# A two-layer interaction network: drains split between ScalarE and VectorE, and a tenth tile multiplied in two parts

## The edit

Each drain becomes one ReLU over all 1024 columns by ScalarE and one `tensor_reduce` over the 64 columns of each sample by VectorE. What waited for the drain of layer 2 now waits for VectorE's sum; what used `x1` waits for ScalarE's ReLU alone. Tile 13 is split too: ScalarE rounds it, GpSimd forms its rest, and TensorE does a part pass where the whole pass was and a rest pass near the end. ScalarE drains layer 2 before `copy_xa(t, 1)` instead of after it.

```diff
-PARTS = (0, 2, 4, 6, 8, 10, 12, 15, 14)
+PARTS = (0, 2, 4, 6, 8, 10, 12, 13, 15, 14)
-RESTS_POOL = (0, 2, 4, 6, 8, 10, 12, 14)
+RESTS_POOL = (0, 2, 4, 6, 8, 10, 12, 13, 14)
...
                 form_rest(t, 12)
+                form_rest(t, 13)
                 form_rest(t, 14)
...
                 else:
+                    sp.wait_ge(s_z1, U)
                     sp.dma_start(z1[0:(CTX - 1) * HSTEP + 1:HSTEP], ctxT).then_inc(s_ctx, 16)
...
+            def sum1(u):
+                dve.wait_ge(s_x1, u + 1)
+                nc.vector.tensor_reduce(z1[:, u * UB:(u + 1) * UB], x1[:].rearrange("p (b d) -> p b d", d=D),
+                                        AXIS.X, ALU.add).then_inc(s_z1, 1)
+
+            def sum2(u):
+                dve.wait_ge(s_relu2, u + 1)
+                nc.vector.tensor_reduce(z2[:, u * UB:(u + 1) * UB], x2_ps[:].rearrange("p (b d) -> p b d", d=D),
+                                        AXIS.X, ALU.add).then_inc(s_x2, 1)
+
...
             layer1(1)
+            sum1(0)
...
                 if 1 <= t < U - 1:
                     split_far(t + 1)
+                if t >= 1:
+                    sum2(t - 1)
                 products2(t, 2)
                 products2(t, 3)
                 products2(t, 4)
                 products2(t, 5)
                 products2(t, 6)
+                if t + 1 < U:
+                    sum1(t + 1)
                 products2(t, 7)
                 form_rest(t, 15)
+            sum2(U - 1)
...
-            def drain1(u, samples):
+            def drain1(u):
                 act.wait_ge(s_mult1, (u + 1) * len(MULT1))
                 if u >= 1:
+                    act.wait_ge(s_z1, u)
                     for i in range(A_ARR):
                         act.wait_ge(s_xa[i], u * 16)
-                ps = x1_ps if u else first_ps
-                for b in samples:
-                    cols = slice(b * D, (b + 1) * D)
-                    last = nc.scalar.activation(x1[:, cols], ps[:, cols], ACT.Relu, bias=b1_sb[:],
-                                                accum_out=z1[:, u * UB + b:u * UB + b + 1])
-                if UB - 1 in samples:
-                    last.then_inc(s_x1, 1)
-
-            def drain2(u, samples):
+                nc.scalar.activation(x1[:], (x1_ps if u else first_ps)[:], ACT.Relu, bias=b1_sb[:]).then_inc(s_x1, 1)
+
+            def drain2(u):
                 act.wait_ge(s_mult2, (u + 1) * len(MULTS))
-                for b in samples:
-                    cols = slice(b * D, (b + 1) * D)
-                    last = nc.scalar.activation(x2_ps[:, cols], x2_ps[:, cols], ACT.Relu, bias=b2_sb[:],
-                                                accum_out=z2[:, u * UB + b:u * UB + b + 1])
-                if UB - 1 in samples:
-                    last.then_inc(s_x2, 1)
+                nc.scalar.activation(x2_ps[:], x2_ps[:], ACT.Relu, bias=b2_sb[:]).then_inc(s_relu2, 1)
...
                 if 1 <= t < U - 1:
                     round_far(t + 1)
+                if t >= 1:
+                    drain2(t - 1)
                 copy_xa(t, 1)
-                if t >= 1:
-                    drain2(t - 1, range(UB))
                 round_part(t, 2)
                 round_part(t, 4)
                 round_part(t, 6)
                 if t + 1 < U:
-                    drain1(t + 1, range(UB))
+                    drain1(t + 1)
                 round_part(t, 8)
                 round_part(t, 10)
                 round_part(t, 12)
+                round_part(t, 13)
                 round_part(t, 15)
...
-                whole(u, 13)
+                part_pass(u, 13)
                 part_pass(u, 12)
                 rest_pass(u, 10)
                 part_pass(u, 15)
                 part_pass(u, 14)
                 rest_pass(u, 12)
+                rest_pass(u, 13)
                 rest_pass(u, 15)
                 rest_pass(u, 14)
```

More of the change, by code:

```diff
@@ L6 @@
 ALU = mybir.AluOpType
+AXIS = mybir.AxisListType
 ACT = mybir.ActivationFunctionType
@@ L34 @@
 PAIRS = (0, 1, 2, 3, 4, 5, 6, 7)
-PARTS = (0, 2, 4, 6, 8, 10, 12, 15, 14)
+PARTS = (0, 2, 4, 6, 8, 10, 12, 13, 15, 14)
 RESTS_DVE = (15,)
-RESTS_POOL = (0, 2, 4, 6, 8, 10, 12, 14)
+RESTS_POOL = (0, 2, 4, 6, 8, 10, 12, 13, 14)
 RESTS_ADD = ()
-MULTS = (("whole", 1), ("part", 0), ("whole", 3), ("part", 2), ("rest", 0), ("whole", 5), ("part", 4), ("rest", 2), ("whole", 7), ("part", 6), ("rest", 4), ("whole", 9), ("part", 8), ("rest", 6), ("whole", 11), ("part", 10), ("rest", 8), ("whole", 13), ("part", 12), ("rest", 10), ("part", 15), ("part", 14), ("rest", 12), ("rest", 15), ("rest", 14))
+MULTS = (("whole", 1), ("part", 0), ("whole", 3), ("part", 2), ("rest", 0), ("whole", 5), ("part", 4), ("rest", 2), ("whole", 7), ("part", 6), ("rest", 4), ("whole", 9), ("part", 8), ("rest", 6), ("whole", 11), ("part", 10), ("rest", 8), ("part", 13), ("part", 12), ("rest", 10), ("part", 15), ("part", 14), ("rest", 12), ("rest", 13), ("rest", 15), ("rest", 14))
 WHOLE = tuple(q for q in range(T2) if q not in PARTS)
@@ L150, in build @@
         s_mult1, s_mult2 = sem("s_mult1"), sem("s_mult2")
-        s_x1, s_x2 = sem("s_x1"), sem("s_x2")
+        s_x1, s_z1 = sem("s_x1"), sem("s_z1")
+        s_relu2, s_x2 = sem("s_relu2"), sem("s_x2")
         s_top1, s_t1, s_top2, s_t2 = sem("s_top1"), sem("s_t1"), sem("s_top2"), sem("s_t2")
@@ L521, in _ @@
             copy_same(1)
-            drain1(0, range(UB))
+            drain1(0)
             act.wait_ge(s_x1, 1)
@@ L549, in _ @@
             act.wait_ge(s_head, 16 * HEAD_LOADS)
-            drain2(U - 1, range(UB))
+            drain2(U - 1)
             relu_top1(0)
@@ L672, in _ @@
             pe.wait_ge(s_ctx, 16)
-            pe.wait_ge(s_x1, U)
+            pe.wait_ge(s_z1, U)
             pe.wait_ge(s_pair2, half2(U - 1, 0))
```

## What the kernel has to compute

```python
def _cin_layer(h, h0, W, b):
    Wr = W.reshape(W.shape[0], Hn, Mn)
    x = jnp.einsum('bhd,bmd,ohm->bod', h, h0, Wr) + b[None, :, None]
    return jax.nn.relu(x)
e = jnp.stack([tbl_f[ids[:, f]] for f in range(32)], axis=1)    # (512, 32, 64)
x1 = _cin_layer(e, e, W1, b1)                                  # (512, 128, 64)
x2 = _cin_layer(x1[:, :64], e, W2, b2)                         # (512, 128, 64)
z = jnp.sum(jnp.concatenate([x1[:, 64:], x2], axis=1), axis=-1)
h = jnp.concatenate([z, dense_ctx], axis=1)
h = jnp.maximum(h @ W_top1 + b_top1, 0.0)
h = jnp.maximum(h @ W_top2 + b_top2, 0.0)
y = h @ W_top3
```

## Baseline

| what | value |
|---|---|
| time, median of 3 runs | 1092.1 us (1091.86 to 1092.76) |
| the profiled execution: its time, its span | 1093.59 us, 1091.8 us |
| granted TensorE clock, mean | 0.991 of full speed |
| TensorE (PE) busy | 1051.1 us, 96% |
| VectorE (DVE) busy | 850.6 us, 78% |
| ScalarE (ACT) busy | 712.5 us, 65% |
| GpSimd (POOL) busy | 731.0 us, 67% |
| chain that ended last | PE 95%, DMA 2%, POOL 1% |
| layer 2's drain, L482: activations, accumulator reads | 150.0 us, 124.8 us for 512 each |
| layer 1's drain, L473: activations, accumulator reads | 146.7 us, 121.2 us for 496 each |
| ScalarE copy of 128x1024 from `xa`, L457 | mean 1019 ns |
| GpSimd's rest, L216 | mean 2380 ns |

### One profiled run, no edit

One profiled execution on the slowest core, in us unless ns is written; L12 is line 12 of the kernel. 1 busy time (PEld: TensorE's weight loads), 2 busy tenths in 40 slices (PEclk: granted clock), 3 DMA queues, 4 the chain that ended last, 5 costly groups with the idle time before them and its releaser, 6 DMA issues.

```text
span 1091.8 us, 11847 instructions
## 1 busy us (share of the span) xinstructions
PE 1051.1 (96%) x3272; PEld 607.9 (56%) x3272; DVE 850.6 (78%) x426; ACT 712.5 (65%) x2477; POOL 731.0 (67%) x389
## 2 busy tenths in 40 slices
PE   2599999999999999999999999999999999999989
PEld 1265555556555555655555565555565555556545
DVE  3588888888888888888888888888888888888740
ACT  0466777766676766677676667777666777766643
POOL 6267676767767666766766676776677676756660
PEclk9799999999999999999999999999999999999989
DMA  7866555566645566655556665555676555566200
GB/s 226 319 239 241 175 186 184 204 246 241 224 170 187 183 223 246 236 210 173 186 188 237 245 236 192 179 187 191 246 246 233 176 185 183 207 231 232 78 1 1
DMA packets 76647, 217.57 MB, mean 199 GB/s; under 512 B 11923, under 2 KB 20372, under 8 KB 76580
## 3 DMA queue, kind: packets, MB, share of 16 engines
q1 hardware_dynamic: 71124, 210.12, 53.6%
q0 software_dynamic: 4096, 4.20, 1.6%
q10 hardware_dynamic: 1360, 2.49, 0.6%
HBM read 174.82 MB, written 8.39 MB: 168 GB/s over the span
## 4 chain that ended last, share of the span: by engine, by line
PE 95%; DMA 2%; POOL 1%; ACTq 0%; ACT 0%; issue 0%; DVE 0%; SPq 0%; DVEq 0%
PE x_ps L560 93%; DMA x_sides<-rows 1%; PE x_ps L567 1%; PE x_ps L651 1%; POOL gathered L209 1%; DMA gathered<-in_table,idx 0%; ACT x_ps L482 0%; ACTq L511 0%; PE xa_ps L640 0%; PE xa_ps L639 0%; DVE feat L339 0%; DMA offs_sb<-in_offs 0%; PE x_ps L659 0%; ACTq L503 0%; DVE feat_x L351 0%
## 5 line engine op out<-in xcount | busy, mean ns | idle before, releaser
L216 POOL TENSOR_TENSOR rest_pool<-feat,part 128x1024 fp32r<-128x1024 f32 x256 | 606.2, 2380 | 295.5 <-ACT part L444 262.6
L381 DVE TENSOR_TENSOR feat<-xa_ps,roll 128x2048 f32<-128x2048 f32 x256 | 582.1, 2284 | 146.5 <-PE x_ps L560 146.5
L560 PE MATMUL x_ps<-feat,w_sb 128*128 128x512 f32 x1392 | 646.8, 598 | 17.0 <-DVE feat L339 12.1
L444 ACT ACTIVATE part<-feat 128x1024 fp32r<-128x1024 f32 x288 | 305.9, 1087 | 260.4 <-DVE feat L381 260.4
L560 PEld LDWEIGHTS x_ps<-feat,w_sb 128*128 128x128 f32 x1392 | 262.0, 190 | 258.6 <-issue 221.4
L560 PE MATMUL x_ps<-part,w_part 128*128 128x512 f32 x576 | 271.5, 552 | 0.0
L560 PE MATMUL x_ps<-part,w_rest 128*128 128x512 f32 x576 | 180.4, 394 | 0.0
L560 PEld LDWEIGHTS x_ps<-part,w_part 128*128 128x128 f32 x576 | 109.4, 190 | 113.4 <-issue 107.5
L482 ACT ACTIVATE x_ps<-x_ps,b_sb 128x64 f32<-128x64 f32 x512 | 150.0, 323 | 34.2 <-PE x_ps L560 34.2
L560 PE MATMUL x_ps<-rest_pool,w_part 128*128 128x512 f32 x512 | 160.3, 394 | 0.0
L209 POOL DMA_INDIRECT gathered<-in_table,idx x128 | 124.2, 970 | 34.6 <-issue 30.2
(11 more groups left out here) (36 smaller groups left out, 145.9 us busy)
## 6 DMA issues: line engine op xcount, KB each, us to landing
roll<-rows SPq DMA_DIRECT2D x256, 512.0 KB, 8.0
xa<-x SPq DMA_DIRECT2D x62, 512.0 KB, 5.4
same<-rows SPq DMA_DIRECT2D x32, 512.0 KB, 4.2
x_sides<-rows SPq DMA_DIRECT2D x120, 128.0 KB, 5.4
rows<-gathered SPq DMA_DIRECT2D x61, 128.0 KB, 1.8
gathered<-in_table,idx POOLq DMA_INDIRECT x128, 3.8
x_sides<-rows ACTq DMA_DIRECT2D x8, 128.0 KB, 6.3
xa<-x ACTq DMA_DIRECT2D x2, 512.0 KB, 7.9
```

What stands on the lines that cost most here:

```text
L216: nc.gpsimd.tensor_tensor(rest_pool[:, nth(u, RESTS_POOL, q) % REST_POOL_RING, :], feat2[:, feat_slot(u, q), :], part[:, part_slot(u, q), ...
L381: nc.vector.tensor_tensor(feat2[:, slot:slot + 2, :], xa_ps[:, i].unsqueeze(1).to_broadcast([P, 2, N]), roll[:, u % BS, j:j + 2, :], ALU.m ...
L444: nc.scalar.activation(part[:, slot:slot + len(tiles), :], feat2[:, feat:feat + len(tiles), :], ACT.Copy).then_inc(s_part, len(tiles))
L560: last = nc.tensor.matmul(ps[:, c * BANK:(c + 1) * BANK], w, x[:, c * BANK:(c + 1) * BANK], start=start, stop=stop)
```

## Forecast, written ahead of the run

The prediction took TensorE to bound the kernel, at about 32.05 us a unit. From 1092.1 us it took 9.8 for tile 13 and 1.8 for the last unit's drain, giving 1080.5 us, range 1078.3 to 1086.

## Timing with the edit

The kernel now needs 4.9% more time.

The changed kernel took 1145.86 us (median; 1144.33 to 1147.34) against 1091.98 us: ratio 1.0493, 95% interval 1.048 to 1.0505. It is 4.9% slower.

The account below looks back on a forecast made before the run.

Parts of the forecast that it names:

- The step that failed: VectorE in the loop: far split ends at 529.0, the second sum near 530.3, before TensorE wants the bank; drains gain nothing.
- fits its waits: GpSimd in the loop: tile 13's extra rest, 2.4 us, was to fit into time GpSimd spends waiting.
- A smaller slip: TensorE after layer 1: it wants the drained bank only at about 531.9, the second sum ending near 530.3.
- The rival that it named: VectorE in the loop: sums slower beside GpSimd make it the limit, about 32.3 us a unit, near 1098 us; slower 0.05.
- Tile 13 saves 0.31 us a unit: TensorE: whole pass 1.71 us, split tile 1.40, removing 0.31 us in each of 32 units, 9.8 us.
- The sums cost what was forecast: VectorE's two new sums: about 1.2 us each, taken up by its waits and idle time.
- The earlier loads at the start: Kernel start: earlier hidden-layer loads might delay the side loads by a microsecond or two.
- The last unit's term: Last unit's drain, uncovered by layer 1: TensorE's 4.2 us wait becomes some 2.4, so 1.8 us is saved.

## Review

### Why the prediction was wrong

**The main cause.** The prediction gave 1080.5 us, faster; the kernel took 1145.86 us, 4.9% slower. The cause is VectorE's far split (`split_x`, one instruction a unit, which TensorE's far pass of layer 1 waits for), a 512-column `scalar_tensor_tensor` with both inputs in SBUF. It didn't get done while GpSimd formed a rest, which reads SBUF too. By itself it takes 0.74 us. Before, one rest stood beside it and it took 2.27 us, 2.5 us ahead of TensorE's need. After, two rests stood beside it without a gap; it took 5.5 us, ended 0.56 us behind the second, and TensorE waited 1.75 us for it in each of 28 units, 49.1 us. Half clock behind ten of these waits cost another 17 us. With GpSimd's second rest held back until the split was done, and all the rest of the change kept, the kernel took 1077.84 us. With the split one place forward in VectorE's queue, and GpSimd left alone, it took 1077.72 us. Two different edits that only part the split from the rests each give back 68 us, and both kernels are then 1.2 to 1.3% faster than the kernel before.

**Why both halves were needed.** The shorter drain, put ahead of `copy_xa`, lets ScalarE round part 2 sooner, so rest 2 is no longer held off for 3.84 us after rest 0. Tile 13's extra rest makes GpSimd's queue, and so rest 0, later against TensorE: rest 0 began 0.15 us before the end of layer 2 in the kernel before, and 1.79 us behind it in the changed kernel. With only the drains changed, a gap of 0.82 us stayed between the two rests, the split took 2.5 us and the kernel 1087.89 us (ratio 0.996). With only tile 13 split, one rest met the far split, which took 3.19 us; TensorE waited some 0.3 us for it in 25 units, 7.7 us in all, and the kernel took 1092.13 us (ratio 0.9999). Together the gap closed.

**The step that failed.** The prediction let the far split end at the same place as before, 2.27 us after its start, and sum 2 behind it with over a microsecond to spare before TensorE needs the bank. It read that 2.27 us as the cost of the instruction; by itself the split takes 0.74 us. Two thirds of the 2.27 us were a wait for another engine, and such a wait changes when the other engine's work moves. In the changed kernel the same step took 5.5 us. The rows had it: 512 columns in 2.27 us beside 2048 columns of `products2` in 2.28 us. The prediction even noted that the split seems to run slower beside GpSimd, but carried this over to the sums and not to the split itself, and booked GpSimd's extra rest as "fits its waits" without asking what it would run beside. A smaller slip did no harm: it had TensorE need the drained bank right behind the far pass, at 531.9. Layer 1's last tile still comes between, so the bank was needed some 1.7 us later; the far split itself was needed earlier, at 531.45.

**The rival that it named** had the two sums slowed beside GpSimd and VectorE as the limit, near 1098 us. The sums took 1.21 us each, beside rests or not, and with both sums in place the kernels with the split out of the way had the full gain. The place was right (VectorE beside GpSimd), the instruction and the size were not.

**Which instructions met it.** The Trainium skill has the rule, on the page "SBUF — State Buffer", section "Who interferes with whom": a VectorE instruction with two SBUF inputs contends with a GpSimd instruction that reads SBUF, the loser is blocked for the whole of the other's instruction, and `tensor_reduce` on this chip doesn't contend. The traces agree: the split ends 0.55 to 0.56 us behind the rest each time, the far tile's product, with two inputs in SBUF, goes from 0.68 to 1.39 us beside a rest, the sums stay at 1.21 us, and `products2`, with one input in PSUM, stays at 2.28 us. The page also says that whoever issues first gets the ports. Here the split's record starts 0.27 us before the first rest's (557.26 against 557.53) and it still ended behind both, so by the records the order of start didn't decide at that distance. With only tile 13 split, VectorE's rest of tile 15 did go ahead of a GpSimd rest whose record starts 1.66 us behind its own, and that rest took 3.4 us instead of 2.4.

**The clock.** The prediction had no term for it. In ten of the 28 units in which TensorE stood for 1.75 us, the granted clock went to 0.50 of full speed (1.2 of 2.4 GHz) just afterwards, and eight matmuls took 5.40 instead of 3.70 us: 17 us in all. So the waits cost a good third more than their own length. Per unit the loop came to 33.57 us without the drop and 35.27 with it, against 31.74 without the wait. That is 28 times 1.83 and ten times 1.70, together the 68 us; of each 1.83 us, 1.75 are the wait that the trace shows.

**What held.** Tile 13 saves 0.31 us a unit: with the split out of the way the unit took 31.74 us against 32.05. The sums cost what was forecast and fit VectorE's slack. The earlier loads at the start did no harm: layer 2 began at 51.18 us after and 51.12 before. The last unit's term had the right sign and was too small: 1.8 us was forecast for the shorter wait, from 4.2 to 2.4 us. The 4.2 us were misread: they begin where the listed row of the chain begins, and TensorE's own row has 4.92. The wait fell from 4.92 to 2.44 us, 2.5 us, and the clock did not drop to half behind it as it had before (first two part matmuls 1.76 us before, 1.02 with only the drains changed), which gave another 2.1 us or so. That accounts for the 1087.89 us of the kernel with only the drains changed, and with it 1092 - 9.8 - 4.6 = 1077.6 us is what the change would have taken, and did take, without the blocked split.

### What to carry to other kernels

When an instruction takes much longer than its elements explain, look for a wait inside its time, which the list of waits for semaphores doesn't show: here 0.74 us of work stood as 2.27 and as 5.49 us. Find what it overlaps with before you carry it into a sum, and ask what the change puts beside it. Two changes that each fit their engine's slack can together close the one gap that a blocked instruction got through. Order two-SBUF-input instructions of VectorE away from GpSimd's, here by a move of one place in the queue: the full change with that move took 1077.72 us, as much as with a wait on GpSimd (1077.84 and 1078.13 us), and it needs no wait.

### What the runs showed of the hardware

- Two GpSimd rests that followed one another without a gap, 4.66 us, held the split through both, in each of 28 units. With a gap of 0.82 us between them it got through.
- That is no rule for every such row. With only tile 13 split, another VectorE instruction with two inputs in SBUF (its rest of tile 15) was held by one rest and got in before the next, which followed without a gap, in 29 units; that next rest then took 3.4 us instead of 2.4. So the block works in both directions. What decides who goes next stays open.
- GpSimd's gathers didn't block the split: beside gathers it took 0.74 us. A gather that began 0.26 us behind the split's start took 1.28 to 1.30 us instead of 0.94, in 28 units, and one that began during the far tile's product took some 1.23 us. That VectorE's instructions caused this was not tried by itself.
- A TensorE wait of 1.75 us was followed by half clock in 10 of 28 units, a wait of 2.44 us in the last unit was not, and one of 4.92 us was. The waits of 1.75 us were all alike and the clocks behind them were not, so the length of a wait alone doesn't tell; what does stays open.
